# Level 2 of a wavelet convolution: four half-array groups in two banks, with the eight shared columns added by VectorE

**Profiler page.** One profiled execution on the slowest core, in us unless ns is written; L12 is line 12 of the kernel. 1 busy time (PEld: TensorE's weight loads), 2 busy tenths in 40 slices (PEclk: granted clock), 3 DMA queues, 4 the chain that ended last, 5 costly groups with the idle time before them and its releaser, 6 DMA issues.

```text
span 1897.9 us, 90556 instructions
## 1 busy us (share of the span) xinstructions
PE 1789.5 (94%) x40544; PEld 1657.1 (87%) x40544; DVE 1482.5 (78%) x2790; ACT 1009.2 (53%) x1584; POOL 962.2 (51%) x966
## 2 busy tenths in 40 slices
PE   0899999999999999999999999999999999999997
PEld 0788889988899899999899998988998899998996
DVE  7777777878787788887788787877887788887864
ACT  7466764545455555554545455544555555554552
POOL 0255454545455545554556464644555455555555
PEclk9999999999999999999999999999999999999999
DMA  7677777676667666767676767666676666766743
GB/s 153 166 220 225 226 217 217 195 200 184 184 201 203 193 193 189 205 193 203 180 207 193 199 192 211 187 187 170 193 201 192 198 190 198 200 189 185 203 130 111
DMA packets 149072, 364.64 MB, mean 192 GB/s; under 512 B 24800, under 2 KB 61664, under 8 KB 148000
## 3 DMA queue, kind: packets, MB, share of 16 engines
q1 hardware_dynamic: 148688, 358.86, 67.4%
HBM read 194.56 MB, written 164.20 MB: 189 GB/s over the span
## 4 chain that ended last, share of the span: by engine, by line
PE 40%; issue 29%; POOL 28%; DMA 1%; DVE 1%; ACT 0%; SPq 0%; DVEq 0%; POOLq 0%
PE O L733 24%; POOL X L355 22%; PE A L733 8%; PE S L726 6%; POOL N L346 6%; PE S L746 2%; DMA table<-XHL 1%; PE S L758 1%; DVE XHL L548 0%; DMA TW<-table 0%; DMA out<-X 0%; ACT ZP L376 0%; DVE X L700 0%; POOL XHL L363 0%; PE S L708 0%
## 5 line engine op out<-in xcount | busy, mean ns | idle before, releaser
L733 PE MATMUL O<-TW,XHL 128*128 128x192 f16 (+3 forms) x24192 | 1155.6, 217 | 21.6 <-issue 10.6
L733 PEld LDWEIGHTS O<-TW,XHL 64*128 64x128 f16 (+1 forms) x24192 | 1015.8, 96 | 105.0 <-issue 59.1
L355 POOL TENSOR_TENSOR X<-X,N 112x448 f32<-112x448 f32 x762 | 764.3, 1041 | 7.5
L346 POOL TENSOR_TENSOR N<-N 112x448 f32<-112x448 f32 x192 | 194.4, 1034 | 889.8 <-ACT N L441 889.8
L596 DVE TENSOR_TENSOR XHL<-S,XHL 128x448 f16<-128x448 f32 x672 | 395.1, 619 | 235.1 <-ACT XHL L402 234.6
L402 ACT ACTIVATE XHL<-S 128x448 f16<-128x448 f32 x672 | 335.5, 542 | 382.5 <-PE S L726 306.0
L619 DVE SCALAR_TENSOR_TENSOR X<-O,X 112x896 f32<-112x896 f32 (+2 forms) x480 | 481.3, 1003 | 65.3 <-PE O L733 62.0
L555 DVE BATCH_NORM_STATS2 ST<-X 112x6 f32<-112x448 f32 x768 | 441.9, 615 | 42.3 <-DMA X<-in_x 40.3
L733 PE MATMUL A<-TW,XH 64*128 64x80 f16 (+7 forms) x7488 | 411.7, 201 | 9.7 <-issue 9.3
L426 ACT ACTIVATE XN<-X,NB,RG 112x1024 f32<-112x1024 f32 (+1 forms) x288 | 387.7, 1379 | 1.3 <-DVE SQ L591 1.3
L733 PE MATMUL A<-TW,XL 64*128 64x96 f16 (+7 forms) x3744 | 379.8, 201 | 4.2 <-issue 4.2
(11 more groups left out here) (58 smaller groups left out, 331.0 us busy)
## 6 DMA issues: line engine op xcount, KB each, us to landing
X<-in_x SPq DMA_DIRECT2D x384, 392.0 KB
out<-X SPq DMA_DIRECT2D x384, 392.0 KB
TW<-table SPq DMA_DIRECT2D x384, 72.0 KB
TW<-table SPq DMA_DIRECT2D x384, 30.0 KB
table<-EC SPq DMA_DIRECT2D x6, 720.0 KB, 6.0
table<-EC SPq DMA_DIRECT2D x4, 600.0 KB, 5.7
table<-EC SPq DMA_DIRECT2D x2, 735.0 KB, 6.0
table<-X SPq DMA_DIRECT2D x1, 579.0 KB, 13.2
```

The source lines that it names most:

```text
L346: op = nc.gpsimd.tensor_tensor(v, v, n, ALU.add)
L355: op = nc.gpsimd.tensor_tensor(v, v, n, ALU.add)
L733: op = nc.tensor.matmul(bank, lhs, rhs, start=not begun[0], stop=True, skip_group_check=True)
```

**Old kernel.**

- time, median of 3 runs: 1907.26 us (1904.58 to 1912.81)
- profiled execution: its own time, its span: 1899.77 us, 1897.9 us
- TensorE matmul busy: 1789.5 us, 94% (40544 matmuls)
- TensorE weight load busy: 1657.1 us, 87%
- VectorE busy: 1482.5 us, 78%
- ScalarE busy: 1009.2 us, 53%
- GpSimd busy: 962.2 us, 51%
- mean granted TensorE clock: 0.991
- matmuls into A: 7488 (high part) and 3744 (low part)
- N2 evacuation by ScalarE (112x224): 96 of 448 ns

**Reference program.**

```python
for i in range(3):
    co = haar2d(cur)                       # (B, C, 4, h, w): ll, lh, hl, hh
    cur = co[:, :, 0]
    flat = dwconv(co.reshape(B, 4 * C, h, w), wconv_w[i]) * wscale[i]     # 5x5, one filter a plane
    level_coeffs.append(flat.reshape(B, C, 4, h, w))
next_ll = 0
for i in reversed(range(3)):
    co = level_coeffs[i].at[:, :, 0].add(next_ll)
    next_ll = ihaar2d(co)
out = x + dwconv(gn(x), base_w) * base_scale + base_b + next_ll           # gn: group norm, 32 groups
```

**Modification.** Bank 0 of A now holds the columns 0 to 35 and bank 1 the columns 28 to 55, each in rows of 36 columns, so that a whole group goes into one bank. The upper half sums both of its tiles into bank 0 (columns 0 to 35), the lower half both of its own into bank 1 (28 to 55). The fifth group is gone: a first pair has the upper tile 0 and the lower tile 1, a second pair the upper tile 1 and the lower tile 0. ScalarE copies 28 columns of each bank to N2 as before, and a new operation of VectorE (n2_add) adds the columns 28 to 35 of bank 0 into N2. TensorE's level 1 and GpSimd's n1_add wait for that addition (n2_evac), ScalarE's copy signals a new semaphore, n2_half. The second pair signals l2_done in place of top_done and bottom_done, so that the wait ahead of the inner part of block 4 is one for the outer part alone.

```diff
...
     MCOL, SHIFT = 144, B
     HC = W // 2
     QC = W // 4
+    REACH_2 = QC // 2 + 8
     HB = HC // 2
     EPS = 1e-5
     PX = PATCH * 2 * 24
...
         fin = sem("fin")
         last_added = sem("last_added")
         l2_done = sem("l2_done")
+        n2_half = sem("n2_half")
         n2_evac = sem("n2_evac")
         l1_done = sem("l1_done")
         n1_evac = sem("n1_evac")
...
                     half_tile(ch, TW1, 1, half, 4 * half)
 
             def load_tw2(ch):
-                wait(sp, l2_done, at(1, ch, -1))
+                wait(sp, l2_done, at(2, ch, -2))
                 for half in range(2):
                     half_tile(ch, TW2, 2, half, 0)
 
...
         def _(pool):
             def n1_add(ch, parts):
                 wait(pool, n1_evac, at(1, ch, 1))
+                wait(pool, n2_evac, at(1, ch, 1))
                 for a in range(2):
                     v, n = n1_pairs(0, parts, a)
                     op = nc.gpsimd.tensor_tensor(v, v, n, ALU.add)
...
                 nc.scalar.activation(dst, src, ACT.Identity, scale=RG[0:P, 0:1], bias=NB[0:P, 0:1]).then_inc(norm_done, 1)
 
             def n2_out(ch):
-                wait(act, l2_done, at(1, ch, 1))
+
+                wait(act, l2_done, at(2, ch, 2))
                 wait(act, n1_ready, at(1, ch))
-                src = A2[0:P, :, 0:4 * 28].rearrange("p b (r c) -> p b r c", r=4)
+                src = A2[0:P, :, 0:4 * REACH_2].rearrange("p b (r c) -> p b r c", r=4)[:, :, :, 0:QC // 2]
                 dst = N2[0:P, :].rearrange("p (r b c) -> p b r c", r=4, b=2)
                 nc.scalar.activation(dst, src, ACT.Identity, scale=0.25 / (S_X * S_W),
-                                     bias=bias[0:P, ch:ch + 1]).then_inc(n2_evac, 1)
+                                     bias=bias[0:P, ch:ch + 1]).then_inc(n2_half, 1)
 
             def n1_out(ch):
                 wait(act, l1_done, at(2, ch, 2))
...
                 o = O2[pair(ch, v)][0:P, :, 0:8 * (e1 - e0)].rearrange("p b (r w) -> p b r w", r=8)
                 nc.vector.scalar_tensor_tensor(t, o, 1.0 / (S_X * S_W), t, ALU.mult, ALU.add).then_inc(fin, 1)
 
+            def n2_add(ch):
+                wait(dve, l2_done, at(2, ch, 2))
+                wait(dve, n2_half, at(1, ch, 1))
+                n = N2[0:P, :].rearrange("p (r c) -> p r c", r=4)[:, :, QC // 2:REACH_2]
+                a = A[0][0:P, 0:4 * REACH_2].rearrange("p (r c) -> p r c", r=4)[:, :, QC // 2:REACH_2]
+                nc.vector.scalar_tensor_tensor(n, a, 0.25 / (S_X * S_W), n, ALU.mult, ALU.add).then_inc(n2_evac, 1)
+
             spread_table(0)
             dve.wait_ge(edges_clear, 2)
             spread_table(1)
...
                 if fresh:
                     stats_mean(last, group_of(ch) + 1)
                 final(ch, 3)
+                n2_add(ch)
                 if more:
                     op = low_t(ch + 1, 4)
                     if fresh:
...
 
 
             wait(dve, n1_evac, at(1, C - 1, 1))
+            wait(dve, n2_evac, at(1, C - 1, 1))
             for a in range(2):
                 v, n = n1_pairs(1, PARTS, a)
                 op = nc.vector.tensor_tensor(v, v, n, ALU.add)
...
 
             def inner(ch, v, begun):
 
-                wait(pe, top_done, at(6, ch, v + 1))
-                wait(pe, bottom_done, at(6, ch, v + 1))
+                wait(pe, top_done, at(UNITS, ch, v + 1))
+                wait(pe, bottom_done, at(UNITS, ch, v + 1))
                 width = REACH[v][1] - REACH[v][0]
                 for j, a0, a1, w0, w1 in columns(v):
                     for part, wp in PRODUCTS:
...
                 for op in outer_1(ch, 1):
                     op.then_inc(l1_done, 1)
 
-            def level_2(ch, n, rows, bank, c0, begun):
-
-                a0, a1 = max(c0 - 4, 28 * bank), min(c0 + 20, 28 * bank + 28)
+            def level_2(ch, n, rows, begun):
+
+                bank, c0, e0 = (0, 16 * n, 0) if rows == TOP else (1, 32 + 16 * n, QC // 2)
+                a0, a1 = max(c0 - 4, 0), min(c0 + 20, QC)
                 for row in range(3):
                     for part, wp in PRODUCTS:
                         lhs = (XL2 if part else XH2)[rows, n, (2 - row) * SHIFT:(2 - row) * SHIFT + 128]
-                        yield add(bank_view(A[bank], 4, 28)[:, :, a0 - 28 * bank:a1 - 28 * bank], lhs,
+                        yield add(bank_view(A[bank], 4, REACH_2)[:, :, a0 - e0:a1 - e0], lhs,
                                   weights(TW2, ch, rows, 4 * row, 4 * row + 4, wp, a0 - c0 + 4, a1 - c0 + 4), begun[bank])
 
             def side_by_side(one, other):
...
                 begun2 = [[False], [False]]
                 wait(pe, h2_low, at(1, ch, 1))
                 wait(pe, n1_evac, at(1, ch))
-                side_by_side(level_2(ch, 0, TOP, 0, 0, begun2), level_2(ch, 0, BOTTOM, 1, 32, begun2))
+                side_by_side(level_2(ch, 0, TOP, begun2), level_2(ch, 1, BOTTOM, begun2))
                 inner(ch, 3, begun[3]).then_inc(o_done, 1)
                 wait(pe, fin, at(UNITS, ch, 3))
                 outer(ch, 4, begun[4])
-                top, bottom = side_by_side(level_2(ch, 1, TOP, 0, 16, begun2), level_2(ch, 1, BOTTOM, 1, 48, begun2))
-                top.then_inc(top_done, 1)
-                bottom.then_inc(bottom_done, 1)
+                for op in side_by_side(level_2(ch, 1, TOP, begun2), level_2(ch, 0, BOTTOM, begun2)):
+                    op.then_inc(l2_done, 1)
                 inner(ch, 4, begun[4])
-                wait(pe, bottom_done, at(6, ch, 6))
-                for op in level_2(ch, 1, TOP, 1, 16, begun2):
-                    pass
-                op.then_inc(l2_done, 1)
                 if more:
                     transposes(ch + 1, 4, group_of(ch) + 1 if fresh else None)
                     transposes(ch + 1, 5)
```

**Estimate beforehand.** The prediction took TensorE, busy for 94% of the span, as the bound. Its terms, 0.24 + 0.09 - 0.12 + 0.06 = 0.27 us a channel, made 26 us in 96 channels; it expected 1881 us, range 1870 to 1895.

**Outcome.** Faster: a run takes 1.2% less time than it did.

The changed kernel took 1881.45 us (median of four runs, 1872.96 to 1887.43), the kernel before 1905.92 us beside it (1899.03 to 1912.81). The ratio is 0.9877, with a 95% interval of 0.9836 to 0.9918: 24.5 us faster, between 16 and 31. The profiled execution took 1878.98 us.

The account below looks back on a forecast made before the run.

Parts of the forecast that it names:

- TensorE is the bound: Where the change acts: TensorE is busy for 94% of the span, so work it no longer issues comes off each channel.
- The nine matmuls: Fifth group of level 2, 32 columns alone on the upper half: removal saves 0.24 us a channel, at 27 ns each.
- The second pair grows: Level 2, second pair, from 64 and 48 to 96 columns on both sides: costs 0.12 us more a channel.
- a pause behind it: Between second pair and inner part of block 4: the wait for the pair to drain goes, saving 0.09 us a channel.
- The first pair shrinks: Level 2, first pair, from 80 and 96 to 80 and 48 columns: about 0.06 us less a channel.
- VectorE's addition costs nothing: After block 3's update: N2 complete near 973.3, level 1 would start near 974.3, leaving about 1 us of slack.
- ScalarE's copy: ScalarE's 0.45 us evacuation to N2: starts some 0.5 us earlier and is over before block 3's update ends at 973.04.
- The rival: Channels with statistics: addition delays VectorE's subtractions and level 1 by about 0.4 us, then about 1912 us; chance slower 0.03.

**Why the prediction was right, and where its sum was off.**

The main cause: TensorE bounds the channel, and the change takes nine matmuls of 32 columns, on one half of the array, out of each. With these nine put back at the same place (same operands, but summed into a part of a bank that nothing reads) and with everything else of the change kept, the kernel took 1906.29 us against 1904.59 us of the kernel before beside it, a ratio of 1.0002 (0.9971 to 1.0034). An ordinary channel, one without a stall and without the end of a group norm's statistics, went from 18.008 to 18.226 us. The nine cost 0.218 us a channel, and the whole change gives 0.197 (18.205 to 18.008). All else in the change comes out near zero: second groups that grew by more than the first ones shrank, against less waiting.

The forecast was 1881 us in a range of 1870 to 1895, and 1881.45 us were measured. It added up 0.27 us a channel, 26 us in all, and the traces show 0.197, which is 18.9 us in 96 channels. Taken from the 1907.26 us that the forecast started from, that gives 1888 us: inside the range, but the last 7 us of the hit are luck, the scatter of the runs being 14 us from the lowest to the highest. The interval of the ratio allows a gain of 16 to 31 us.

Some words for what follows. Level 2 consists of two pairs of groups; in a pair one group runs on the upper and one on the lower half of the array. Each block of level 0 has an outer and an inner part, which also run on halves and sum into the same two banks with the halves exchanged; so the inner part waits until the outer part is complete. Behind the first pair come the inner part of block 3 and the outer part of block 4, behind the second pair comes the inner part of block 4. Point by point:

- TensorE is the bound, so time taken from it arrives. Right. All other stages of its channel kept their length within 2 ns, and the channel shortened by what the stages around level 2 lost (0.196 us).
- The nine matmuls were put at 0.24 us, 27 ns each. They run at 25 ns; the stage lost 0.217 us.
- The second pair grows from 64 and 48 columns to 96 and 96, put at 0.12 us more, and a pause behind it goes, put at 0.09 us: 0.03 us more in sum. Measured 0.039: the pair up to its last matmul grew by 0.126 us, and the distance from there to the inner part fell from 0.111 to 0.024. Right in size, but the reason for the pause was wrong. The forecast said that the inner part of block 4 waited for the pair to drain and that the change took this wait away. The semaphore count it waits for is reached by the outer part of block 4, before as after. With that outer part issued earlier in the kernel before (ahead of the inner part of block 3), and no wait or matmul taken out, the pause went and the channel fell from 18.205 to 18.106 us. And a wait that truly stands for the pair's end cost 0.27 us when it was put into the changed kernel. So the change shed the pause because its wider matmuls cover the wait, and not because it dropped one.
- The first pair shrinks from 80 and 96 columns to 80 and 48, put at 0.06 us less. This is the step that failed: the pair and the stage behind it lost only 0.018 us together. The forecast named rows for the 0.06 that begin with the second pair, and took a pair to cost its wider side. The upper half has its 80 columns either way, nine matmuls at 35 ns, and then stands for 0.03 us until the outer part of block 3 is complete. It stood there as long in the kernel before; the lower half with its 96 columns was then the later one.
- What the pairs cost shows when these waits are out of the way. With the outer part of block 4 moved ahead of the inner part of block 3 in both kernels, the channel takes 18.106 us without the change and 17.973 with it, 0.133 less. The nine give 0.217 of that, so the pairs cost 0.084 us more, where the forecast had 0.12 - 0.06 = 0.06. An estimate from the measured paces: by the wider side of each pair it would be 9 times ((35 + 42) - (42 + 29)) ns = 0.054 us, and by the half with the longer way through both pairs 9 times ((35 + 42) - (42 + 25)) ns = 0.09 us. The second is nearer. The remaining 0.064 us of the measured 0.197 are waiting that the change shed: the move saves 0.099 us in the kernel before and only 0.035 in the changed one.
- VectorE's addition costs nothing. Right. The kernel without it had the same channel, 18.008 us; the addition takes 0.19 us, on an engine that waits for ScalarE anyway, and ends 1.09 us ahead of TensorE's level 1, where the forecast had about 1 us. ScalarE's copy came 0.39 us earlier, counted from the first pair, and not 0.5; it was still over 0.02 us before VectorE's update of block 3.
- The rival, a delay in the channels with statistics, did not happen: they fell from 18.536 to 18.345 us.

The three misses, 0.042 (first pair), 0.023 (the nine) and 0.009 us (second pair), are the 0.07 us between the sum and the measurement.

The Trainium skill, page "TensorEngine Tiling (Array Packing)", section "Key Properties", states that different tiles of the array run their weight loads and matmuls in parallel and independently. The traces agree, with a limit: in the first pair of the changed kernel the lower half issued its matmuls of 48 columns at 25 ns while the upper half took 35 ns for its own of 80. But the wait behind that pair held both halves: they went on within 6 ns of each other, and the lead of the lower one, 0.08 us, was lost.

**What to carry to other kernels.**

A group of matmuls that runs on one half of the array alone costs its full time, here 25 ns for each matmul of 32 columns. It can pay to let the partner half's matmuls grow, and to hand the overlap of a few columns to an engine with idle time, so that no such group is left. When two halves run side by side, add up the time of each half's matmuls over the whole stretch between two waits, and not the wider side of each pair. Before shortening work that stands between a producer and a wait for it on the same engine, look how long the wait needs to be covered, and count which increment it really waits for. Here 0.35 to 0.39 us from the producer's last matmul were needed, and issuing the producer one stage ahead took 0.10 us off a channel of the kernel before.

**What the runs showed of the hardware that was not expected.**

**The latency of TensorE's wait for itself.** From the last matmul of the outer part of block 4 to the first of the inner part that waits for it passed 354 ns in the kernel before, and 355 ns in the changed kernel with the lower half's two tiles exchanged (medians over the 96 channels). In the second case the wide group's last matmul started just then too, so that only the first number is surely the wait's. It is 157 ns after the recorded end of that matmul. Behind the first pair, where the inner part of block 3 waits for its outer part, it was 388 ns in the kernel before and 383 ns in the changed one, 186 and 181 ns after the recorded end. With a wait for the second pair's end put into the changed kernel, the inner part of block 4 came 94 ns after the recorded end. Why these differ stays open; ends of matmuls are modelled.

**Pace by width on a half.** Starts of successive matmuls on the same half lay 25 ns apart for 32 and for 48 columns, 29 for 64, 35 for 80 and 42 for 96. From 48 to 32 columns nothing is saved by narrowing.

**Order.** The Trainium skill, page "TensorE: Matmul & The Clock Gate", section "The mechanism", states that matmuls start and end strictly in program order. The trace of the changed kernel differs: in the first pair the two groups are issued in turn, and yet the last matmul of 48 columns starts at 1492.72 us, 3, 38 and 74 ns before the last three of 80 columns, which come ahead of it in the program. The measurement decides: between halves with different widths the order of the starts is not kept, so here one increment on the last matmul of one half would say nothing of the other. The kernels here signal from both.

**Stalls.** In each kernel 32 to 39 of the 95 intervals were more than 0.5 us longer than the ordinary ones, in all 63 to 78 us of a run, while TensorE's waits are put down to "issue" and to loads of the weight tables. The sum did not follow the change in any run. A part of it comes with TensorE's clock: in the kernel before, seven channels hold stretches, 27 us in all, in which the granted clock was at the lower of its two levels (1.2 GHz), and these channels are 29 us over the ordinary ones; in the changed kernel it is four channels, 17 us and 18 us. What causes the rest was not tried.
